# Attention's order of work written out as a list, with single units weighed later and each PSUM bank given by a table

## The chip, the cores and the metric

The kernel runs on the 8 cores of one Trainium2 chip, all with the same program. Batch entry b is computed by cores 2b and 2b+1: both do its whole attention and routing, and each computes one half of the 128 output columns of the experts. The metric is device time in microseconds (us) of the slowest core. A core has five engines with queues of their own: TensorE (PE in the rows, PEld for its weight loads), VectorE (DVE), ScalarE (ACT), GpSimd (POOL) and SyncE (SP), which issues the transfers.

## The reference

One adaLN transformer block: causal attention with 16 heads of 8 columns, then a mixture of 8 experts in which each expert takes the 128 tokens of highest affinity.

```
x: (4, 512, 128)
mod = (silu(c) @ wmod).reshape(4, 6, 1, -1);  sa, ca, ga, sb, cb, gb = its six parts
ga, gb = (2 * (g >= 0) - 1) * maximum(abs(g), 0.25)
h = layernorm(x) * (1 + ca) + sa
q, k, v = heads of h @ Wq.T, rotated by RoPE; h @ Wk.T, rotated; h @ Wv.T
probs = softmax(causal(q @ k.T / sqrt(8)))
x = x + ga * ((probs @ v) @ Wo.T)
h = layernorm(x) * (1 + cb) + sb
affinity = softmax(h @ gate_w.T over 8 experts); top 128 tokens of each expert
x_e = (silu(x_in @ w_gate.T) * (x_in @ w_up.T)) @ w_down.T
x = x + gb * scatter_add(gating * x_e)
```

## The kernel before

**Units.** Attention is cut into 11 units (UNITS, line 44). A unit is a query tile t of 128 tokens with some of four sets of heads: units 0 and 1 are tile 1 with two sets each, unit 2 is tile 0 with all four, units 3 to 6 are tile 2 with one set each, units 7 to 10 tile 3. The 128 rows of the array are used as four row groups of 32 (RT = 4), each with its own four heads, so every step of a unit comes four times, i = 0 to 3, each time with a PSUM bank of its own.

**Steps of a unit u.**
- first_scores(u) (line 666, its matmuls on L642, the causal mask added on L646): scores with queries as rows, into banks ("max", u, i).
- take_maxima (L1071, VectorE): the row maxima of one such bank, which frees it.
- turn_maxima(u) (L696): turns the maxima to lie along columns, into one bank ("turn", u).
- place_maxima(u) (L1080, VectorE): adds them into a spare row of q_sets, so that the second scores come out with the maximum taken off.
- second_scores(u) (line 672, L661): scores with keys as rows, into banks ("exp", u, i). They wait for place_maxima(u).
- exponentiate(u, i) (L491, ScalarE): probs from one such bank, which frees it. probs has four buffers, so unit u + 4 waits until unit u was weighed.
- mask_unit(u) (L356, GpSimd): zeroes probs above the diagonal.
- weigh(w, units) (L720): probs times values for a group of units (WEIGHED, line 49; from unit 3 on a group has two units), into bank ("out", w). The products with the diagonal tile wait for the mask. copy_out(w) (L499, ScalarE) reads it.

**What follows the attention**, for a group g of query tiles (GROUPS: tiles 0 and 1, tile 2, tile 3), in finish(name, g): "heads" (L751) turns the output, norm_output (VectorE) divides by the sums, "normed" (L756) turns it back, copy_normed (ScalarE) reads it, "project" (L761) applies Wo, add_residual and centre (VectorE) give the centred x, "centred" (L766) turns it, copy_turned (ScalarE) reads it, "route" (L771) gives the logits, then take_logits (VectorE), soften (ScalarE, L519) and take_affinity (VectorE). "gates" computes the gates ga and gb and, in the same bank, the modulation sb and cb (L610); "shift" the part of the logits that comes from sb; "warm" is a number of dummy products. After the last group the ranks of expert 0 are counted, and then the experts run one after another, to the end.

**What sets the order.** Each engine runs its own list in order. TensorE's is a loop over s: second_scores(s), first_scores(s + 2), turn_maxima(s + 1), then a weighing from WEIGH_AFTER and small steps from FINISH_AFTER; after it the last unit is weighed, and the steps of TAIL follow. VectorE's and ScalarE's loops over s are written to fit. Banks are given out by score_uses: it lists the uses in TensorE's order, and use number n gets bank n mod 8. A use waits (when_free) until all earlier uses of its bank have been read; full and free are counting semaphores of each bank.

**Transfers.** SyncE loads the weights of expert e in two halves of 320 KB. The first waits for the mask of unit e, the second until the bank ("turn", e + 2) was read.

Of the kernel before, what the change touches and what calls it, by code (L numbers as in the profile page):

```python
# [22 lines left out]
B, S, D = 4, 512, 128  # L23
# [9 lines left out]
RT = 4  # L33
# [16 lines left out]
WEIGH_AFTER = {1: 0, 2: 1, 3: 2, 5: 3, 7: 4, 9: 5, 10: 6}  # L50
# [3 lines left out]
FINISH_AFTER = {1: [("gates", 0)], 3: [("shift", 0)], 4: [("heads", 0)], 5: [("normed", 0)], 6: [("project", 0)],  # L54
                8: [("centred", 0), ("heads", 1)], 9: [("route", 0), ("normed", 1)], 10: [("project", 1), ("warm", 0)]}
TAIL = [("warm", 1), ("heads", 2), ("centred", 1), ("warm", 2), ("normed", 2), ("route", 1), ("warm", 3), ("project", 2),
        ("warm", 4), ("spread", 0), ("centred", 2), ("warm", 5), ("route", 2), ("count", 0), ("warm", 6)]

DUMMIES = (5, 2, 2, 2, 3, 2, 5)
# [15 lines left out]
def score_uses():  # L75

    order = [("modulation", 0), ("xn", 0), ("xn", 1)]
    order += [(n, half) for half in range(2) for n in ("k", "k_turned", "q", "q_turned")]
    order += [("max", 0, i) for i in range(RT)] + [("v", 0)] + [("max", 1, i) for i in range(RT)] + [("turn", 0)]
    for s in range(N_UNITS):  # L80
        order += [("exp", s, i) for i in range(RT)]
        if s + 2 < N_UNITS:
            order += [("max", s + 2, i) for i in range(RT)]
        if s + 1 < N_UNITS:
            order.append(("turn", s + 1))
        if s in WEIGH_AFTER:
            order.append(("out", WEIGH_AFTER[s]))
        order += FINISH_AFTER.get(s, [])
    return order + TAIL
# [37 lines left out]
def build(nc, x, small, wmod, attn_w, expert_w, rope, bits, out):  # L127
    with ExitStack() as ctx:
# [109 lines left out]
        late_steps, late_sets = sem("late_steps"), sem("late_sets")  # L238
        masked = sem("masked")
# [70 lines left out]
        def _(pool):  # L310
# [76 lines left out]
            for u in range(N_UNITS):  # L387
                mask_unit(u)
                if u == 2:
# [3 lines left out]
                    pool.wait_ge(mod_ready, 3)  # L393
                    pool.tensor_scalar(gate_scaled[:, :], gate_sb, modulate[:, 1, 1:2], None, ALU.mult).then_inc(scaled_ready, 1)
# [42 lines left out]
        def _(act):  # L437
# [97 lines left out]
            for s in range(N_UNITS):  # L535
                if s - 1 in WEIGH_AFTER and s - 1 < N_UNITS - 1:
                    copy_out(WEIGH_AFTER[s - 1])
                if s == 6:
                    copy_normed(0)
                if s == 9:  # L540
                    copy_turned(0)
                if s == 10:
                    copy_normed(1)
                for i in range(RT):
                    exponentiate(s, i)
                    if i == 3 and s == 9:
                        first_part(0)
                    if i == 1 and s == 10:
                        soften(0)
# [47 lines left out]
        def _(pe):  # L597
# [103 lines left out]
            def weigh(w, units):  # L701
# [22 lines left out]
                if units[-1] == WEIGHED[w][-1]:  # L724
                    last.then_inc(full[k], 1)
# [4 lines left out]
            def finish(name, g):  # L730
# [3 lines left out]
                if name == "gates":  # L734
# [3 lines left out]
                    for half in range(2):  # L738
                        pe.matmul(bank[half * HALF:(half + 1) * HALF, k, D:D + 1], wmod_sb[:, 5 * D:5 * D + HALF], sc[:, :],
                                  start=True, stop=True)  # L740
                    last = modulation(1, k, D + 2)
                elif name == "shift":
                    pe.wait_ge(mod_ready, 3)
# [73 lines left out]
            for s in range(N_UNITS):  # L817
                second_scores(s)
                if s + 2 < N_UNITS:
                    if UNITS[s + 2][0] == 2:  # L820
                        pe.wait_ge(late_sets, 6)
                    first_scores(s + 2)
                if s + 1 < N_UNITS:
                    turn_maxima(s + 1)
                if s == N_UNITS - 1:
                    weigh(len(WEIGHED) - 1, WEIGHED[-1][:1])
                elif s in WEIGH_AFTER:
                    weigh(WEIGH_AFTER[s], WEIGHED[WEIGH_AFTER[s]])
                for name, g in FINISH_AFTER.get(s, []):
                    finish(name, g)  # L830
            weigh(len(WEIGHED) - 1, WEIGHED[-1][1:])
            for name, g in TAIL:
                finish(name, g)
# [155 lines left out]
        def _(dve):  # L989
# [62 lines left out]
            def take_gates():  # L1052
# [4 lines left out]
                take_modulation(1, k, D + 2).then_inc(mod_ready, 1)  # L1057
# [6 lines left out]
                                         op0=ALU.add, op1=ALU.mult).then_inc(gate_steps, 1)  # L1064

# [69 lines left out]
            for i in range(RT):  # L1135
                take_maxima(0, i)
            take_maxima(1, 0)
            place_maxima(0)
            for i in range(1, RT):
                take_maxima(1, i)  # L1140
# [186 lines left out]
```

## Time and profile before

| | us |
|---|---|
| median of 3 runs | 121.47 |
| lowest and highest | 120.95, 122.19 |
| profiled execution, its own time | 121.13 |
| its span (slowest core, core 7) | 119.4 |
| spans of the eight cores | 117.3 to 119.4 |
| busy, core 7: TensorE | 103.3 (87%) |
| weight loads | 84.8 (71%) |
| VectorE | 78.4 (66%) |
| ScalarE | 53.9 (45%) |
| GpSimd | 33.6 (28%) |

The span runs from the first to the last instruction of a core; the rest of the execution's time lies outside it. The engines work at the same time, so the busy times don't add up to the span. A busy time counts every moment in which at least one instruction is in flight, also one that advances slowly. The chain of waits is read backwards from the last instruction: each piece is what the next one waited for, and "issue" is time for which nothing that the profile shows was waited for. An L and a number is the line of the kernel; a matmul in fp32 shows as two records, so the 16 matmuls of one second_scores are 32 records.

### The profile page before, as it was taken

Reading aid. Unit: us, or ns where it says so; the run is one execution under the profiler, and the core shown is the slowest. Engines: PE = TensorE matmul, PEld = TensorE weight load, DVE = VectorE, ACT = ScalarE, POOL = GpSimd, SP = SyncE. Lnnn points to the kernel's source line nnn. Section 1 sums busy time; section 2 is a strip of 40 time slices with the busy share of each in tenths; the row PEclk is TensorE's granted clock in tenths of the full one; section 3 lists DMA queues with packets and bytes.
Section 4 is the critical chain, followed back from the end, with each engine's and each line's share of the span. In section 5 each row is a group of like instructions: output and inputs, shape, how many; then the busy total and the mean of one; then the engine's idle time right before and its main releaser. Section 6 shows DMA issues by size and latency. Waiting matters only on the chain.

```text
span 119.4 us, 4463 instructions; the slowest of 8 cores (117.3 to 119.4 us)
## 1 busy us (share of the span) xinstructions
PE 103.3 (87%) x1816; PEld 84.8 (71%) x1816; DVE 78.4 (66%) x273; ACT 53.9 (45%) x124; POOL 33.6 (28%) x86
## 2 busy tenths in 40 slices
PE   0389997899999989996999775799999999999980
PEld 0357786678978757785688543379899998999950
DVE  5846489368765935994651538796987987978331
ACT  4533746552663525261756733734522433333410
POOL 6230490304083220212314253700123033033210
PEclk9999999999999999999999999999999999999998
DMA  3981000031735865557030000000000000000001
GB/s 84 232 203 53 0 5 3 5 110 13 217 110 160 203 190 125 123 206 225 9 109 0 0 5 0 0 0 5 3 0 5 0 0 5 0 5 0 3 0 49
DMA packets 3764, 7.37 MB, mean 62 GB/s; under 512 B 544, under 2 KB 1056, under 8 KB 3744
## 3 DMA queue, kind: packets, MB, share of 16 engines
q1 hardware_dynamic: 3600, 7.07, 21.6%
q8 instruction: 15, 0.25, 1.0%
q14 instruction: 5, 0.04, 0.1%
q10 hardware_dynamic: 144, 0.01, 0.1%
HBM read 6.95 MB, written 0.13 MB: 59 GB/s over the span
## 4 chain that ended last, share of the span: by engine, by line
PE 71%; DVE 16%; issue 5%; ACT 4%; POOL 1%; DVEq 0%; ACTq 0%
PE bank L661 10%; PE bank L642 8%; PE bank L720 7%; PE bank L924 7%; PE bank L912 6%; DVE maxima L1071 6%; PE bank L631 5%; PE bank L884 4%; PE bank L696 4%; PE bank L646 3%; PE bank L938 3%; PE bank L954 3%; ACT probs L491 2%; PE bank L797 2%; PE bank L854 2%
## 5 line engine op out<-in xcount | busy, mean ns | idle before, releaser
L1071 DVE TENSOR_REDUCE maxima<-bank 128x1 f32<-128x384 f32 (+3 forms) x44 | 26.1, 637 | 14.6 <-PE bank L646 14.6
L491 ACT ACTIVATE probs<-bank 128x512 f32<-128x512 f32 (+1 forms) x44 | 21.1, 564 | 16.1 <-PE bank L661 16.1
L356 POOL TENSOR_SCALAR_AFFINE_SELECT probs<-probs 128x512 f32<-128x512 f32 x16 | 9.9, 635 | 38.1 <-ACT probs L491 33.8
L661 PE MATMUL bank<-q_sets,k_kinds 32*128 32x128 f32 x320 | 15.7, 287 | 2.5 <-issue 1.1
L661 PEld LDWEIGHTS bank<-q_sets,k_kinds 32*128 32x128 f32 x320 | 13.0, 185 | 4.9 <-issue 2.5
L642 PE MATMUL bank<-k_kinds,q_sets 32*128 32x256 f32 (+3 forms) x128 | 14.8, 450 | 0.1
L1215 DVE SCALAR_TENSOR_TENSOR beats<-bank,affinity,later 128x512 bf16<-128x512 f32 (+3 forms) x28 | 13.7, 546 | 0.0
L720 PE MATMUL bank<-probs,v_sb 128*32 128x128 f32 x320 | 10.4, 274 | 0.9 <-ACT probs L491 0.8
L720 PEld LDWEIGHTS bank<-probs,v_sb 128*32 128x32 f32 x320 | 8.5, 110 | 1.8 <-issue 1.4
L572 ACT ACTIVATE x_exp<-bank,modulate 128x128 f32<-128x128 f32 x8 | 3.7, 458 | 13.5 <-PE bank L884 13.5
L428 POOL CAST y_parts<-y 128x64 bf16<-128x64 f32 x7 | 1.7, 236 | 26.8 <-DVE y L1260 26.8
L912 PE MATMUL bank<-x_exp,weights 128*128 128x128 f32 x64 | 9.2, 286 | 0.0
L924 PE MATMUL bank<-x_exp,weights 128*128 128x128 f32 x64 | 9.1, 286 | 0.0
L642 PEld LDWEIGHTS bank<-k_kinds,q_sets 32*128 32x128 f32 x128 | 7.8, 185 | 1.8 <-DVE maxima L1071 0.6
L646 PEld LDWEIGHTS bank<-bits_sb 32*128 32x128 bf16 x256 | 6.4, 92 | 3.3 <-issue 2.0
L924 PEld LDWEIGHTS bank<-x_exp,weights 128*128 128x128 f32 x64 | 7.8, 191 | 1.4 <-issue 1.4
L1251 DVE TENSOR_TENSOR inner<-bank,silu 128x512 f32<-128x512 f32 (+1 forms) x9 | 5.7, 632 | 4.5 <-PE bank L924 4.5
L912 PEld LDWEIGHTS bank<-x_exp,weights 128*128 128x128 f32 x64 | 7.7, 191 | 0.5
L591 ACT ACTIVATE silu<-bank 128x512 f32<-128x512 f32 (+1 forms) x9 | 4.9, 550 | 6.6 <-PE bank L912 6.6
L646 PE MATMUL bank<-bits_sb 32*128 32x32 bf16 (+3 forms) x256 | 7.1, 194 | 0.6 <-issue 0.6
L884 PE MATMUL bank<-onehot,xn_parts 128*128 128x128 bf16 x96 | 6.7, 219 | 0.0
L884 PEld LDWEIGHTS bank<-onehot,xn_parts 128*128 128x128 bf16 x96 | 6.0, 98 | 0.3 <-issue 0.2
(153 smaller groups left out, 175.6 us busy)
## 6 DMA issues: line engine op xcount, KB each, us to landing
weights<-in_expert_w SPq DMA_DIRECT2D x16, 320.0 KB, 3.6
rope_sb<-in_rope SPq DMA_DIRECT2D x2, 256.0 KB, 5.5
x_sb<-in_x SPq DMA_DIRECT2D x1, 256.0 KB, 2.8
attn_sb<-in_attn_w SPq DMA_DIRECT2D x1, 256.0 KB, 4.8
wmod_sb<-in_wmod SPq DMA_DIRECT2D x1, 256.0 KB, 6.2
wmod_sb<-in_wmod SPq DMA_DIRECT2D x1, 128.0 KB, 2.8
attn_sb<-in_attn_w SPq DMA_DIRECT2D x1, 128.0 KB, 5.3
out_x<-result SPq DMA_DIRECT2D x1, 128.0 KB, 2.0
```

The lines of the kernel that those rows point to most:

```text
L356: last = pool.affine_select(out=w, in_=w, compare_op=ALU.is_ge, fill=0.0, base=0, pattern=[[0, RT], [1, 128]], channel_multiplier=-1)
L491: act.activation(probs[:, u % 4, i, 0:width(u)], bank[:, bank_of("exp", u, i), 0:width(u)], ACT.Exp, scale=SCALE).then_inc(free[bank_of("e ...
L631: pe.matmul(bank[:, bank_of(name, half), 0:S // 2], attn_sb[:, m, :], h_t[:, columns], start=True, stop=True).then_inc(full[bank_of(name, ...
L642: last = pe.matmul(at[:, n, :], q_sets[rt, j, t * 128:(t + 1) * 128], k_kinds[rt, j // 2, 0:128 * (t + 1)], start=(n == 0), stop=False)
L646: last = pe.matmul(at[:, slot, 128 * t + 32 * c:128 * (t + 1)], shifted[rt, 96 - 32 * c:224 - 32 * c], causal[rt, 0:128 - 32 * c], start=F ...
L661: last = pe.matmul(at[:, slot, kt * 128:(kt + 1) * 128], k_kinds[rt, j // 2, kt * 128:(kt + 1) * 128], q_sets[rt, j, t * 128:(t + 1) * 128 ...
L720: last = pe.matmul(bank[rows(i), k, column:column + 128], v_sb[:, kt, SETS * i + j, :], probs[:, u % 4, i, at:at + 128], start=(u == WEIGH ...
L884: last = pe.matmul(bank[:, 2, 0:SLOTS], xn_parts[:, t, n, :], onehot[:, e % 2, t, :], start=(t == 0 and n == 0), stop=(t == T - 1 and n == ...
L912: last = pe.matmul(tiles_of(to)[:, k, :], weights[:, e, k * 128:(k + 1) * 128], x_exp[:, e % 2, :], start=True, stop=True)
L924: last = pe.matmul(tiles_of(to)[:, k, :], weights[:, e, INNER + k * 128:INNER + (k + 1) * 128], x_exp[:, e % 2, :], start=True, stop=True)
L1071: dve.tensor_reduce(maxima[:, u % 2, first:first + 120 * (len(sets) - 1) + 1:120], score_bank("max", u, i), AX.X, ALU.max).then_inc(free[b ...
L1215: last = dve.scalar_tensor_tensor(out=beats[:, e % 2, t, 0:width], in0=bank[:, 0, t * 128:S], scalar=affinity[:, t, e:e + 1], in1=later[:, ...
```

## The change

- WEIGH_AFTER, FINISH_AFTER, TAIL and score_uses are gone. The order of the three engines is written out as plain calls.
- BANKS is a table of all uses in TensorE's order, each with the bank for every i. It is no longer a rotation.
- first_scores runs up to four units ahead of second_scores (before: two).
- The groups of two units are weighed one unit at a time with other work between; ScalarE then waits for first_weighed before it writes over the probs of a group's first unit.
- The late modulation (sb, cb) has a step and a bank of its own, "late", ahead of "gates". The small steps stand at other places.
- GpSimd computes wo_gated and gate_scaled after the mask of unit 1, not of unit 2.

Code and computation of each step stay the same, and so does everything behind the attention.

```diff
-WEIGH_AFTER = {1: 0, 2: 1, 3: 2, 5: 3, 7: 4, 9: 5, 10: 6}
+BANKS = [
+    ("modulation", 0, "0"), ("xn", 0, "1"), ("xn", 1, "2"),
...
+    ("max", 0, "3456"), ("v", 0, "7"), ("max", 1, "0123"), ("turn", 0, "4"), ("max", 2, "7560"),
+    ("exp", 0, "1243"), ("late", 0, "7"), ("turn", 1, "5"), ("gates", 0, "6"), ("max", 3, "1720"),
...
-for number, name in enumerate(score_uses()):
-    USES[name] = (number % ROTATING, TOTAL[number % ROTATING])
-    TOTAL[number % ROTATING] += 1
+for name, number, banks in BANKS:
+    for i, k in enumerate(banks):
+        USES[(name, number, i) if len(banks) > 1 else (name, number)] = (int(k), TOTAL[int(k)])
+        TOTAL[int(k)] += 1
...
                     earlier = [w for w, units in enumerate(WEIGHED) if u - 4 in units][0]
-                    when_full(act, "out", earlier)
+                    if u - 4 == WEIGHED[earlier][-1]:
+                        when_full(act, "out", earlier)
+                    else:
+                        act.wait_ge(first_weighed, earlier - 2)
...
-                if units[-1] == WEIGHED[w][-1]:
-                    last.then_inc(full[k], 1)
+                last.then_inc(full[k] if units[-1] == WEIGHED[w][-1] else first_weighed, 1)
```

TensorE's list in the early and middle rounds, as it is written now:

```diff
+            first_scores(2)
+            second_scores(0)
+            finish("late", 0)
+            turn_maxima(1)
+            finish("gates", 0)
+            pe.wait_ge(late_sets, 6)
+            first_scores(3)
+            second_scores(1)
+            turn_maxima(2)
+            first_scores(4)
+            second_scores(2)
+            finish("shift", 0)
+            weigh(0, (0,))
+            first_scores(5)
+            first_scores(6)
+            weigh(1, (1,))
+            turn_maxima(3)
+            turn_maxima(4)
+            turn_maxima(5)
+            first_scores(7)
+            second_scores(3)
+            weigh(2, (2,))
+            second_scores(4)
+            turn_maxima(6)
+            finish("heads", 0)
+            second_scores(5)
+            first_scores(8)
+            weigh(3, (3,))
+            second_scores(6)
+            turn_maxima(7)
+            weigh(3, (4,))
+            first_scores(9)
+            second_scores(7)
+            finish("normed", 0)
+            turn_maxima(8)
+            weigh(4, (5,))
+            first_scores(10)
+            weigh(4, (6,))
+            second_scores(8)
+            turn_maxima(9)
+            finish("project", 0)
+            turn_maxima(10)
+            second_scores(9)
...
```

**TensorE, end of attention.** Before, from the turn of unit 10's maxima on: the weighing of the pair 7 and 8 (x32) stands between second_scores(9) and second_scores(10), and that of unit 9 (x16) with project 1 and five dummies between second_scores(10) and the last weighing.

```order
L696 MATMUL bank<-ident,maxima 32x128 x4
L720 MATMUL bank<-probs,v_sb 32x128 x32
L771 MATMUL bank<-gate_scaled,x_turned 128x8 x2
L756 MATMUL bank<-ident,o_norm 128x128
L661 MATMUL bank<-q_sets,k_kinds 128x128 x16
L720 MATMUL bank<-probs,v_sb 32x128 x16
L761 MATMUL bank<-wo_gated,o_t 128x128
L776 MATMUL bank<-ident_b 128x256 x5
L720 MATMUL bank<-probs,v_sb 32x128 x16
```

Now, from the weighing of unit 7 on (L677 are second scores, L736 weighings, L768 heads, L773 normed, L783 centred, L788 route, L778 project, L793 dummies):

```order
L736 MATMUL bank<-probs,v_sb 32x128 x16
L768 MATMUL bank<-ident,o_raw 128x128 x2
L677 MATMUL bank<-q_sets,k_kinds 128x128 x16
L736 MATMUL bank<-probs,v_sb 32x128 x16
L773 MATMUL bank<-ident,o_norm 128x128
L783 MATMUL bank<-ident,x_centred 128x128 x2
L736 MATMUL bank<-probs,v_sb 32x128 x16
L788 MATMUL bank<-gate_scaled,x_turned 128x8 x2
L778 MATMUL bank<-wo_gated,o_t 128x128
L793 MATMUL bank<-ident_b 128x256 x5
L736 MATMUL bank<-probs,v_sb 32x128 x16
```

Two weighings and four short steps now stand between the second scores of unit 10 and the last weighing; the weighing of unit 7 alone stands ahead of them.

**VectorE, start.** Before, the first placement (the addition into q_sets of two sets) follows five reductions:

```order
L1071 TENSOR_REDUCE maxima<-bank 128x2 x5
L1080 TENSOR_TENSOR q_sets<-q_sets,bank 128x2x128
L1071 TENSOR_REDUCE maxima<-bank 128x2 x3
L1071 TENSOR_REDUCE maxima<-bank 128x4
L1080 TENSOR_TENSOR q_sets<-q_sets,bank 128x2x128
L1071 TENSOR_REDUCE maxima<-bank 128x4 x3
```

Now it follows seven, and the late modulation (L1093, L1094) is taken between the reductions of unit 2:

```order
L1149 TENSOR_REDUCE maxima<-bank 128x2 x7
L1158 TENSOR_TENSOR q_sets<-q_sets,bank 128x2x128
L1149 TENSOR_REDUCE maxima<-bank 128x2
L1149 TENSOR_REDUCE maxima<-bank 128x4 x3
L1093 COPY modulate<-bank 128x1
L1094 TENSOR_SCALAR modulate<-bank 128x1
L1149 TENSOR_REDUCE maxima<-bank 128x4
L1158 TENSOR_TENSOR q_sets<-q_sets,bank 128x2x128
```

The placement of unit 0, for which its second scores wait, has moved behind two more reductions.

**VectorE, before the last unit.** Now the residual and the centring of group 0 (L1175 to L1189) stand between the placements of unit 9 and unit 10:

```order
L1149 TENSOR_REDUCE maxima<-bank 128x1 x5
L1158 TENSOR_TENSOR q_sets<-q_sets,bank 128x128
L1175 TENSOR_TENSOR x<-bank,x_sb 128x256
L1182 BN_STATS stats<-x 128x6 x2
L1185 BN_AGGR moments<-stats 128x2 x2
L1187 TENSOR_SCALAR var<-moments 128x2
L1189 TENSOR_SCALAR x_centred<-x,moments 128x128 x2
L1158 TENSOR_TENSOR q_sets<-q_sets,bank 128x128
```

Before, they stood ahead of the first reduction of unit 9, and the placement of unit 10 followed only norm_output:

```order
L1071 TENSOR_REDUCE maxima<-bank 128x1 x3
L1088 RECIPROCAL recip<-bank 128x16
L1090 TENSOR_TENSOR o_norm<-bank,recip 128x128
L1080 TENSOR_TENSOR q_sets<-q_sets,bank 128x128
L1120 SCALAR_TENSOR_TENSOR logits<-bank,rstd,logit_shift 128x8 x2
```

## Rows read from the trace of the kernel before

**Rows 1.** which cores: span and mean granted TensorE clock of two cores
```profile
core 6: 117.6 us, clock 0.983
core 7: 119.4 us, clock 0.996
```

**Rows 2.** windows, core 7: stretch, length, each engine's busy (instructions), clock, DMA
```profile
19.25:66.40 47.15, 44.38 (x1042) 35.84 (x1043) 29.18 (x71) 23.76 (x58) 11.86 (x20) 1.00 0.42 115
```

**Rows 3.** chain of waits, core 7: start us, us, what; blocks that ran undisturbed
```profile
27.83 0.87 PE bank L720 x32
...
29.87 1.10 PE bank L661 x32
...
30.97 0.68 PE bank L642 x8
...
31.65 0.31 PE bank L646 x15
...
31.96 0.36 PE bank L696 x8
...
36.84 0.32 PE bank L744 x2
...
37.15 0.88 PE bank L661 x24
...
44.21 1.32 PE bank L720 x48
...
46.82 0.89 PE bank L642 x6
...
47.71 0.22 PE bank L646 x14
...
48.32 0.64 PE bank L761 x4
...
61.49 1.75 PE bank L720 x64
```

**Rows 4.** chain of waits, core 7: after unit 10's second scores
```profile
65.06 1.08 ACT probs L491 x2
66.14 0.56 ACT soft L519 x4
66.70 0.98 ACT probs L491 x2
67.68 0.14 issue
67.81 1.18 PE bank L720 x32
```

**Rows 5.** chain of waits, core 7: pieces without a releaser inside the loop
```profile
42.97 0.56 issue
...
54.39 1.10 issue
```

**Rows 6.** timeline of core 6, TensorE: its last weighing
```profile
65.28 1.14 PE L720 MATMUL bank<-probs,v_sb 128*32 128x128 f32 x32 [0.80 <-ACT probs L491]
```

**Rows 7.** timeline, core 7, VectorE, ScalarE, GpSimd: start, us, what, [idle before]
```profile
19.14 1.88 DVE L1071 TENSOR_REDUCE maxima<-bank 128x2 f32<-128x512 f32 x3
...
28.50 1.48 DVE L1071 TENSOR_REDUCE maxima<-bank 128x1 f32<-128x384 f32 x3
...
20.60 2.06 ACT L491 ACTIVATE probs<-bank 128x512 f32<-128x512 f32 x4 [0.94 <-PE bank L661]
...
58.81 0.63 POOL L356 TENSOR_SCALAR_AFFINE_SELECT probs<-probs 128x512 f32<-128x512 f32 x1 [4.34 <-DVE q_sets L1080]
```

**Rows 8.** windows: core 0 (two), then core 4; clock ahead of DMA share
```profile
40.00:66.00 26.00, 24.65 (x523) 19.39 (x520) 15.96 (x43) 14.35 (x37) 5.30 (x9) 1.00 0.42 119
...
73.00:77.00 4.00, 3.90 (x23) 2.00 (x24) 2.29 (x14) 2.36 (x6) 2.26 (x8) 0.57 0.00 0
...
73.00:77.00 4.00, 3.14 (x22) 1.64 (x22) 3.12 (x19) 2.93 (x8) 2.96 (x10) 1.00 0.00 0
```

More of the change, by code:

```diff
@@ L49 @@
 WEIGHED = [(0,), (1,), (2,), (3, 4), (5, 6), (7, 8), (9, 10)]
-WEIGH_AFTER = {1: 0, 2: 1, 3: 2, 5: 3, 7: 4, 9: 5, 10: 6}
 OUT_OF_GROUP = (0, 3, 5, 7)
[L54 to L57, printed above, removed]
 DUMMIES = (5, 2, 2, 2, 3, 2, 5)
+BANKS = [
[17 rows of a table added]
+]
 ROTATING = 8
@@ L533, in second_part, with exponentials @@
                 act.copy(xn_parts[:, tiles, 1, :], xn_rest[:, tiles, :]).then_inc(xpart2, 1)
[L535 to L549, printed above, removed]
+            def exponentials(u, first=0, end=RT):
+                for i in range(first, end):
+                    exponentiate(u, i)
+            exponentials(0)
+            exponentials(1)
+            exponentials(2)
+            copy_out(0)
+            copy_out(1)
+            exponentials(3)
+            copy_out(2)
+            exponentials(4)
+            exponentials(5)
+            exponentials(6)
+            copy_out(3)
+            exponentials(7, 0, 1)
+            copy_normed(0)
+            exponentials(7, 1, 4)
+            copy_out(4)
+            exponentials(8)
+            exponentials(9)
+            first_part(0)
+            exponentials(10, 0, 3)
+            copy_turned(0)
+            exponentials(10, 3, 4)
+            copy_normed(1)
+            soften(0)
+            copy_out(5)
             second_part(0)
@@ L738, in finish @@
                     for half in range(2):
-                        pe.matmul(bank[half * HALF:(half + 1) * HALF, k, D:D + 1], wmod_sb[:, 5 * D:5 * D + HALF], sc[:, :],
-                                  start=True, stop=True)
-                    last = modulation(1, k, D + 2)
+                        last = pe.matmul(bank[half * HALF:(half + 1) * HALF, k, D:D + 1], wmod_sb[:, 5 * D:5 * D + HALF],
+                                         sc[:, :], start=True, stop=True)
+                elif name == "late":
+                    pe.wait_ge(in_mod_late, 16)
+                    last = modulation(1, k, 0)
                 elif name == "shift":
-                    pe.wait_ge(mod_ready, 3)
+                    when_read(pe, "late", 0)
                     last = pe.matmul(bank[:, k, 0:E], modulate[:, 1, 0:1].to_broadcast([128, 128]), gate_sb,
@@ L816, in _ @@
             turn_maxima(0)
[L817 to L830, printed above, removed]
@@ new lines, in _ @@
+            first_scores(9)
[10 more added lines that the diff above has]
+            second_scores(9)
+            weigh(5, (7,))
+            finish("heads", 1)
+            second_scores(10)
+            weigh(5, (8,))
+            finish("normed", 1)
@@ new lines, in _ @@
+            finish("centred", 0)
+            weigh(6, (9,))
+            finish("route", 0)
+            finish("project", 1)
+            finish("warm", 0)
+            weigh(6, (10,))
+            finish("warm", 1)
+            finish("heads", 2)
+            finish("centred", 1)
+            finish("warm", 2)
+            finish("normed", 2)
+            finish("route", 1)
+            finish("warm", 3)
+            finish("project", 2)
+            finish("warm", 4)
+            finish("spread", 0)
@@ L835, in turn_halves @@
+            finish("centred", 2)
+            finish("warm", 5)
+            finish("route", 2)
+            finish("count", 0)
+            finish("warm", 6)
             def turn_halves():
@@ L1064, in take_gates, with take_late, take_shift @@
                                          op0=ALU.add, op1=ALU.mult).then_inc(gate_steps, 1)
+            def take_late():
+                when_full(dve, "late", 0)
+                take_modulation(1, bank_of("late", 0), 0).then_inc(free[bank_of("late", 0)], 1)
+            def take_shift():
+                when_full(dve, "shift", 0)
+                dve.tensor_copy(logit_shift[:, :], bank[:, bank_of("shift", 0), 0:E]).then_inc(free[bank_of("shift", 0)], 1)
             def take_maxima(u, i):
```

87 lines of the change are left out of this document (40 added, 47 removed), and 14 rows, old and new, of the table BANKS.

## The prediction

> **What bounds the kernel now.** I first read which core is slowest and how long the last part of each takes. Core 7 sets the span, 119.4 us, at a mean granted clock of 0.996 [rows 1]. The timed execution around this profile took 121.13 us, so 1.7 us lie outside the span; the median of the runs shown is 121.47 us. The sum below is made against 121.13.
>
> Then the windows by stage. From 19.25 to 66.40 TensorE has work in flight for 44.4 of 47.2 us, and no other engine is near that: VectorE 29.2, ScalarE 23.8, GpSimd 11.9 [rows 2]. A reader could stop there and say that TensorE is full. It isn't: matmul durations overlap, so a matmul that waits behind a blocked bank still counts. The chain of waits gives a better measure, since its pieces follow each other without overlap. From it I take a price for each block that the attention loop is made of, where the block ran undisturbed [rows 3]:
> - second scores: 1.10 for a unit with 32 records, 0.88 for one with 24. Seven and four of them: 11.2 us.
> - first scores: 0.68 + 0.31 for a unit of query tile 2, 0.89 + 0.22 for tile 3, four each, 8.4; unit 2 has 32 fp32 records (like the 1.10 row) and 64 masking records (four times the 0.22 row), 2.0. Together 10.4.
> - turned maxima: 0.36 per set, 14 sets after unit 0: 5.0.
> - weighing: 0.87 for each of three units of the first tiles, 1.32 for each of two pairs of tile 2, 1.75 for each of two pairs of tile 3: 8.8.
> - the short products between (gates, late modulation, shift, heads, normed, project, centred, route, dummies), twelve between 0.32 and 0.64, at 0.45: 5.4.
>
> That is 40.8 us of work. Before, the stretch from the first second_scores (19.3) to the end of the last weighing (67.81 + 1.18 = 69.0) [rows 4] is 49.7 us. So 8.9 us are lost in it on core 7. Where they are:
> - 1.66 us in two pieces with no releaser, 0.56 at 42.97 and 1.10 at 54.39 [rows 5]. Nothing in the program is waited for there; core 6, which has its last weighing at 65.28 [rows 6] instead of 67.81, has no such pieces. I read them as late arrivals of instructions while expert weights are landing.
> - about 1.4 us before the last weighing. After unit 10's second scores the chain is not on TensorE: two exponentials, then 0.56 of softmax activations that stand between them, two more exponentials (1.08 + 0.56 + 0.98), and 0.14 to the last weighing [rows 4]. TensorE has only project 1 and five dummies for that time.
> - the other 6 us in small pieces: a block waits for a bank whose reader is behind, in the fixed rotation over eight banks.
>
> After the last weighing nothing is changed by the edit: on core 7 from 67.81 to 119.4, 51.6 us [rows 1, 4].
>
> **The change, part by part.** No arithmetic is added; one increment (first_weighed) costs nothing of note, and the late modulation only gets its own bank. What changes is order and banks. I walk TensorE's new list on core 7's clock, a block starting at the later of the end of the one before and the read that frees its bank. The readers' prices: a reduction of 512 columns 0.60 (0.46 of 384, from 1.48 for three), an exponential of 512 columns 0.5 (0.4 for 384, in proportion), a mask 0.63 [rows 7].
>
> *Start.* VectorE now does three reductions of unit 1 ahead of place_maxima(0), not one, so this ends at 20.1, not 19.2. TensorE is given first_scores(2) meanwhile (18.8 to 20.7), so the first second_scores begin at 20.75, 1.5 later than before. That costs nothing while TensorE is busy, but ScalarE begins 1.5 later too, which is paid back only if it isn't the bound later. At 23.8 of 47 us busy it isn't.
>
> *Early rounds.* Ends in my walk: second 0 at 21.9, turn 1 23.1, gates 23.75, first 3 24.75, second 1 25.9, turn 2 26.9, first 4 27.9, second 2 29.1 (0.1 for bank 6), shift and weigh 0 30.3, first 5 31.2, first 6 32.5 (it waits 0.3 for bank 2, until copy_out(0) has followed the four exponentials of unit 2), weigh 1 and turns 3, 4, 5 34.45, first 7 36.1 (0.45 for bank 3: turn 4 is placed only after three reductions of unit 6), second 3 36.9, weigh 2 37.9. VectorE is the one that lags here.
>
> *Middle.* Weighing one unit at a time puts a block of 0.7 to 0.9 us between scores, where TensorE would wait for ScalarE. Ends: second 4 38.7, heads 0 39.7, second 5 40.5, first 8 41.8, second 6 43.3, weigh 4 44.3, first 9 45.5, second 7 46.6, weigh 5 48.05, first 10 49.3, weigh 6 50.0, second 8 51.1, project 0 52.1, second 9 53.55. No wait above 0.1, but about ten handovers with under 0.2 to spare.
>
> *End.* place_maxima(10) now stands behind add_residual(0) and centre(0), eight small VectorE operations, which I put at 0.25 each, 2 us (between 0.14 for one of the four softmax records [rows 4] and 0.6 for a reduction [rows 7]); weigh 7 and heads 1 cover it, and second 10 ends at 55.95. ScalarE reads it by 58.8, with copy_turned(0) between, and the mask is done at 59.5. TensorE has in that time weigh 8, normed 1, centred 0, weigh 9, route 0, project 1 (waits 0.25 for copy_normed(1)) and the dummies, to 60.1. So the 1.4 us stall is gone: the masks are no longer last, and soften(0) stands behind the exponentials. The last weighing ends at 61.1. If weigh 8 and 9 did not cover it, the stall would be back at up to 1.4.
>
> *Transfers.* SyncE's triggers hang on masked and on the turn banks. They come closer together: the halves of experts 1 and 2 start within 1 us around 34.5, as turns 3, 4, 5 are placed in a row. Weights are needed only in the expert stage, so their lateness costs nothing; what they can hit is instruction arrival.
>
> *Sum.* Bare walk: 61.1 against 69.0, -7.9. Ten tight handovers at 0.1 (the chain shows 0.14 where one engine hands over to the next [rows 4]): +1.0. Late instructions, for which the rows give 0 (core 6) to 1.66 (core 7): I take 1.1, nearer to the slowest core since it is the slowest that counts. This gives -5.8 for core 7, 115.3. But then another core may be last. Cores 0 and 6 run a spell at half the clock in the thin stretch after attention: core 0 was granted 0.57 on average from 73 to 77, where core 4 had 1.00 [rows 8], and core 6 needs 52.3 us from its last weighing to the end [rows 1, 6] against 51.6 of core 7. That is +0.7 where such a core is last: **116.0 us**.
>
> *A rule weighed.* On core 0 the granted clock is 1.00, the 2.4 GHz level, through 40 to 66 with TensorE at work for 24.65 of 26 us [rows 8]. The Trainium skill, "TensorE: Matmul & The Clock Gate", section "Seeing it yourself", says that a die is taken to 13/16 of the clock once three of its cores run dense matmuls. By the row nothing changes; by the rule the new, denser attention would be slowed. The trace has not shown it at a density only some 10% lower.
>
> **Rivals.**
> - *Half the gain* (117.5 to 120.2). For: the walk is tight, and one late reader passes its lateness to the next bank, since every bank is written into the table; the reads that TensorE waits for stand in queues in order. Four or five handovers of 0.5 instead of 0.1 give +2, and instruction arrivals at 1.7 another 0.6: 118.5. Against: TensorE's list has slack for the readers after each wait.
> - *No change* (120.2 to 122.4). The late start (1.5) is not made up, and the new waits of first 6 and first 7 grow to one or two microseconds each because VectorE, with fourteen reductions and one placement from 25 on, falls behind: 6 us of the 7.9 gone. Against: VectorE has 18 us free in this stretch.
> - *Slower, by instruction arrival.* Place: TensorE's stream, about eight times in the loop, now with transfers of three weight halves queued at once. Price 0.56 to 1.10 each [rows 5]. It decides when six or seven of the eight come late by 1.1: the 7.9 are used up with the 1.0 of handovers, and the time is 121 to 122.5. Against: only two were late before at the same total of bytes.
> - *Slower, by clock.* TensorE is granted less than full clock in the denser attention loop. Each tenth costs 40.8 / 0.9 - 40.8 = 4.5 us; at two tenths less it is 10.2, which is over the gain: 126. The nearest row of a lower clock is core 0's 0.57, in a thin stretch [rows 8]. Against: 1.00 in the dense rows. The Trainium skill's rule above is this mechanism; by its 13/16 the cost would be 9.4.
>
> **How the numbers follow.** Chances: the forecast (113.2 to 117.5) 0.60, half the gain 0.22, no change 0.11, slower by arrival 0.04, slower by clock 0.03. About 1% is what a measurement of this kernel can tell from no change. Faster by over 1% is the first two, 0.82; within 1% 0.11; slower 0.07. The range: its lower end is the bare walk without late instructions or handovers, 121.13 - 7.9 = 113.2; the upper one takes in most of the half-gain case, 119.3.
>
> **What would show it.** Right: the last weighing starts near 62 on the slowest core, with no wait for probs before it; second 0 starts near 20.7; first 6 and first 7 begin with short waits for o_raw and VectorE; the time from the last weighing to the end stays 51.6 to 52.6. Wrong: waits of TensorE for reductions (maxima) or placed maxima (q_sets) above 0.5 us in the middle; more pieces without a releaser than two; a granted clock below 1.00 before 60 us.

## The result, and the profile after

The changed kernel takes 117.37 us (median of 4, 117.22 to 118.50) against 121.47 us. The ratio is 0.968 with a 95% interval of 0.964 to 0.972: faster by 4.1 us. The forecast was 116.0 in a range of 113.2 to 117.5, so 5.1 off 121.13, where 3.7 was measured between the profiled executions (121.13 and 117.47). The result lies 0.13 under the upper end of the range. Of the runs below, one execution of after_half_late (126.35 us) and one of late_dummies (125.56 us) had two cores at a mean granted clock of 0.81 to 0.84 and stand outside the comparisons.

| us, core 7 | before | after |
|---|---|---|
| span | 119.41 | 115.75 |
| first turned maxima start | 18.10 | 18.26 |
| last weighing ends | 68.95 | 65.51 |
| the loop, from one to the other | 50.85 | 47.25 |
| from there to the end | 50.45 | 50.19 |

I call the stretch of the third and fourth lines the loop; it is read off the timelines as the end of the last weighing less the start of the first turned maxima. From here on it serves as the measure, since it can be read on all eight cores of one execution:

| loop, us | core 0 | 1 | 2 | 3 | 4 | 5 | 6 | 7 | median |
|---|---|---|---|---|---|---|---|---|---|
| before | 49.34 | 49.61 | 49.34 | 50.18 | 50.60 | 49.62 | 48.75 | 50.85 | 49.6 |
| after | 46.57 | 45.70 | 45.41 | 45.96 | 46.28 | 45.41 | 45.19 | 47.25 | 45.8 |

The page after: TensorE's busy time is 1 us less (102.4 against 103.3) though its work is the same; that fits with fewer matmuls in flight that wait, since waiting ones count as busy. The granted clock of TensorE is in the upper level in every slice.

```profile
span 115.7 us, 4461 instructions; the slowest of 8 cores (113.2 to 115.7 us)
PE 102.4 (89%) x1816; PEld 81.9 (71%) x1816; DVE 78.1 (67%) x273; ACT 53.6 (46%) x124; POOL 33.9 (29%) x86
...
PEclk9999999999999999999999999999999999999999
...
q8 instruction: 15, 0.25, 0.8%
```

The end of the loop in the chain of waits, core 7 (start, us, what), which answers to [rows 4]. L677 are second scores, L736 weighings, L773 normed, L783 centred, L788 route:

```profile
59.48 1.10 PE bank L677 x32
60.59 1.01 PE bank L736 x32
61.60 0.26 PE bank L773
61.86 0.22 PE bank L783 x2
62.08 1.01 PE bank L736 x32
63.09 0.56 PE bank L788 x4
```

Every piece is TensorE at work: the two pairs of exponentials with the softmax between them are gone from the chain. So is VectorE. In the chain before, it held three stretches of the loop on core 7, together 5.4 us, where TensorE's next step waited until maxima were read or placed:

```profile
18.80 0.42 DVE q_sets L1080
19.22 1.81 DVE maxima L1071 x3
...
22.87 0.69 DVE maxima L1071
23.57 0.35 DVE q_sets L1080
...
57.77 0.69 DVE maxima L1071
58.47 0.19 DVE q_sets L1080
58.66 1.21 DVE maxima L1071 x2
```

After, core 7's chain has no piece of VectorE or ScalarE from 18.26 to the route at 63.09. The timeline of the same core shows the last weighing in a row with the five dummies ahead of it, without idle time in brackets (in [rows 6], core 6 before, it had 0.80):

```profile
63.79 0.71 PE L793 MATMUL bank<-ident_b 128*128 128x256 bf16 x5
64.43 1.08 PE L736 MATMUL bank<-probs,v_sb 128*32 128x128 f32 x32
```

What stands against the walk is in the middle. Two pieces of 0.79 without a releaser, answering to [rows 5], and slow blocks beside them: first scores of unit 9 (L658, L662) from 45.66 to 48.7, 3.0 us where the walk had 1.2, and the weighing of unit 7, 2.06 where it had 0.9.

```profile
45.66 1.05 PE bank L658 x2
46.72 0.79 issue
47.51 0.25 PE bank L658
...
57.05 0.79 PE bank L736 x23
57.84 0.79 issue
58.62 0.49 PE bank L736 x9
```

And the first scores of unit 7 (L658) with the second scores of unit 3 behind them, where the walk had only 0.45 of waiting:

```profile
33.47 0.77 PE bank L712 x24
34.24 1.40 PE bank L658 x6
...
36.66 0.76 PE bank L677 x20
37.43 0.01 issue
37.44 1.08 PE bank L736 x32
38.52 1.23 PE bank L677 x21
```

### The profile page after: what moved, and what is told of

It is laid out like the page before. It is cut to its first block, busy times and chain, and to the rows that moved or that the text cites. A ratio compares the mean times of both kernels' runs of the same rounds, so it can differ in the third digit from the quotient of the medians.

```text
span 115.7 us, 4461 instructions; the slowest of 8 cores (113.2 to 115.7 us)
## 1 busy us (share of the span) xinstructions
PE 102.4 (89%) x1816; PEld 81.9 (71%) x1816; DVE 78.1 (67%) x273; ACT 53.6 (46%) x124; POOL 33.9 (29%) x86
## 4 chain that ended last, share of the span: by engine, by line
PE 76%; DVE 13%; issue 5%; ACT 2%; POOL 1%; DVEq 0%; ACTq 0%
PE bank L677 10%; PE bank L658 9%; PE bank L736 8%; PE bank L993 7%; PE bank L981 6%; PE bank L647 5%; PE bank L712 4%; PE bank L953 4%; PE bank L1007 3%; PE bank L1023 3%; PE bank L662 2%; DVE maxima L1149 2%; PE bank L814 2%; PE bank L923 2%; DVE v_sb L1062 2%
## 5 line engine op out<-in xcount | busy, mean ns | idle before, releaser
L1149 DVE TENSOR_REDUCE maxima<-bank 128x1 f32<-128x384 f32 (+3 forms) x44 | 25.4, 634 | 10.3 <-PE bank L662 10.3
L658 PE MATMUL bank<-k_kinds,q_sets 32*128 32x256 f32 (+3 forms) x128 | 14.2, 461 | 0.8 <-issue 0.8
L677 PE MATMUL bank<-q_sets,k_kinds 32*128 32x128 f32 x320 | 13.5, 284 | 0.0
L677 PEld LDWEIGHTS bank<-q_sets,k_kinds 32*128 32x128 f32 x320 | 11.5, 186 | 1.1 <-issue 1.0
L736 PE MATMUL bank<-probs,v_sb 128*32 128x128 f32 x320 | 11.4, 276 | 0.8 <-issue 0.8
L736 PEld LDWEIGHTS bank<-probs,v_sb 128*32 128x32 f32 x320 | 8.3, 109 | 2.1 <-POOL probs L356 1.1
L658 PEld LDWEIGHTS bank<-k_kinds,q_sets 32*128 32x128 f32 x128 | 6.1, 184 | 4.0 <-issue 3.0
L662 PEld LDWEIGHTS bank<-bits_sb 32*128 32x128 bf16 x256 | 5.2, 92 | 3.3 <-issue 2.4
L647 PE MATMUL bank<-h_t,attn_sb 128*128 128x256 f32 x16 | 6.1, 567 | 0.2 <-ACT h_t L447 0.2
```

Source lines behind the costliest of these rows:

```text
L647: pe.matmul(bank[:, bank_of(name, half), 0:S // 2], attn_sb[:, m, :], h_t[:, columns], start=True, stop=True).then_inc(full[bank_of(name, ...
L658: last = pe.matmul(at[:, n, :], q_sets[rt, j, t * 128:(t + 1) * 128], k_kinds[rt, j // 2, 0:128 * (t + 1)], start=(n == 0), stop=False)
L662: last = pe.matmul(at[:, slot, 128 * t + 32 * c:128 * (t + 1)], shifted[rt, 96 - 32 * c:224 - 32 * c], causal[rt, 0:128 - 32 * c], start=F ...
L677: last = pe.matmul(at[:, slot, kt * 128:(kt + 1) * 128], k_kinds[rt, j // 2, kt * 128:(kt + 1) * 128], q_sets[rt, j, t * 128:(t + 1) * 128 ...
L736: last = pe.matmul(bank[rows(i), k, column:column + 128], v_sb[:, kt, SETS * i + j, :], probs[:, u % 4, i, at:at + 128], start=(u == WEIGH ...
L1149: dve.tensor_reduce(maxima[:, u % 2, first:first + 120 * (len(sets) - 1) + 1:120], score_bank("max", u, i), AX.X, ALU.max).then_inc(free[b ...
```

## The experiments

**Are the missing microseconds late instructions, or handovers of banks?** The first edit takes the weight transfers out of the attention and leaves the rest alone.

```diff
             for e in range(E):
-                sp.wait_ge(masked, e + 1)
+                if e == 0:
+                    sp.wait_ge(masked, N_UNITS)
...
-                when_read(sp, "turn", e + 2)
```

> The kernel after, but no expert weight is requested before the mask of the last unit; the sixteen transfers then start in a row. Theory A (TensorE's instructions arrive late because the weight transfers are in the way, and that is most of what the new loop loses over the walk): the pieces without a releaser (0.79 at 47 and 0.79 at 58 on core 7) vanish on all cores, the stretch from the first turned maxima to the end of the last weighing falls from 45.2 to 47.3 (by core) to 43.5 to 44.5, and the spread over cores goes. Theory B (the loss is in the handovers of banks): that stretch stays within 0.5 of 45.2, its value on the best core. For the whole time: 16 x 320 KB land within about 25 us of 62, each expert's weights ahead of their use, so by A 115.5 to 116.5, by B 117.4; if the weights come too late, waits of TensorE for them and over 118.

Measured: 115.70 us, ratio to the kernel before 0.953 (0.947 to 0.959), below the interval of the kernel after. The loop takes 44.26 to 44.28 us on all eight cores, and TensorE's timelines have no idle piece without a releaser left in it (the chain of core 1 keeps four of 0.02 to 0.23 us; the kernel after has them too). Theory A holds for what the cores differ in. What stays over the walk's 43.0 is 1.26 us on every core. The same edit in the kernel before:

> The kernel before with the same late transfers. It tells how much of the 3.8 us gain of the loop is the order alone. If late instructions cost both kernels the same, the stretch falls from 48.8 to 50.9 to about 48.3 on all cores and the gain of the order alone is 48.3 less that of after_late, about 4.3. If the new order suffers more from them than the old one (it runs TensorE denser), the gain of the order alone is 5 or more. If the new order suffers less, it is 3.5 or less.

Measured: 119.81 us, 0.987 (0.984 to 0.990), the loop 48.72 to 48.75 on all cores. That was the value of core 6 before, the one core without such pieces [rows 6]. So the order alone is worth 48.74 - 44.26 = 4.5 us. The transfers cost the old loop 0.9 (median core) to 2.1 (core 7), the new one 1.6 to 3.0: in these two profiled executions the new order suffers more. The order's own gain, 4.5, is nevertheless nearer the 4.3 forecast for equal cost than the 5 forecast for more, and in the whole times the cost is the same: 121.44 (the kernel before beside these runs) less 119.81 is 1.6, and 117.37 less 115.70 is 1.7. That the denser order suffers more is therefore not shown.

**Do they belong to the instruction stream?** Forty small products ahead of everything move all later instructions 80 places on.

```diff
             pe.wait_ge(ident_ready, 2)
-            warm_up(WARM_UP[0])
+            for _ in range(40):
+                pe.matmul(bank[:, 0, 0:2], ident_b[:, :], ident_b[:, 0:2], start=True, stop=True)
```

> The kernel after with 40 two-column products of the identity added to TensorE's stream while it waits for its first input, so that every later instruction stands 80 instructions further on. Theory (the pieces without a releaser are instructions that come in blocks, and late while weights land): the pieces are again 0.3 to 1.1 long but lie some 80 records earlier in the work, 1 to 2 us before the places at 47 and 58, in other steps than the first scores of unit 9 and the weighing of unit 7. Rival (they belong to the steps themselves, by data or banks): they stay at the same two matmul groups. With neither, the time is that of the kernel after, 117.4.

Measured: 117.84 us in one execution. On all eight cores a piece of 0.49 to 1.89 now lies in the weighing of unit 5, ahead of its last 4 records, and none at the old places (two cores have another of 0.2 at 33). It was forecast at 0.3 to 1.1 in two places on a core; it is one, and up to 1.89. Timeline of its slowest core, core 1 (idle time before the row in brackets):

```profile
48.82 0.85 PE L737 MATMUL bank<-probs,v_sb 128*32 128x128 f32 x20
51.56 0.41 PE L737 MATMUL bank<-probs,v_sb 128*32 128x128 f32 x4 [1.89 <-issue]
```

In the kernel after, core 0 has its pieces in the first scores of unit 9, after 2 records, and in the weighing of unit 6, after 11 (five other cores have one in the weighing of unit 7, after 23, which is 120 records further on):

```profile
46.28 0.71 PE L658 MATMUL bank<-k_kinds,q_sets 32*128 32x512 f32 x3 [0.33 <-issue]
...
51.27 0.62 PE L736 MATMUL bank<-probs,v_sb 128*32 128x128 f32 x11
52.45 0.63 PE L736 MATMUL bank<-probs,v_sb 128*32 128x128 f32 x13 [0.56 <-issue]
```

From the second piece, after 11 records of that weighing, 40 matmuls back (11, the 24 of the first scores of unit 10, 5 of the weighing of unit 5) is the place after record 19 of 24; the shifted kernel has it after 20. So the step doesn't matter and the place in the stream does. Between the two pieces of core 0 lie 22 + 32 + 2 + 8 + 24 + 24 + 11 = 123 records of matmuls, each with a weight load, so some 250 instructions. The Trainium skill, "Runtime: NRT & Kernel Launch", section "Instruction fetch mechanics", says that instructions are fetched in blocks of 16 KiB, 256 instructions; the trace agrees, with 15 transfers of together 0.25 MB on the instruction queue and this distance. It calls crossing a block mostly hidden; with weights in flight the idle pieces at a crossing are 0.2 to 1.9 us here.

That the block itself is late can be read off the same queue. The block for which core 7 waits at 47 was transferred from 45.21 to 46.15, and TensorE went on at 47.51. In after_late the same core's transfer of that block began at 40.80. Counted from the start of the loop that is 27.0 us against 23.3; it took 0.94 and 1.06 us, so it began late and was not slow. The instruction queue of core 7 in the windows 45.1 to 45.3 of the kernel after and 40.7 to 41.0 of after_late (transfers, MB, share):

```profile
q8 instruction: 1, 0.02, 29.3%
...
q8 instruction: 1, 0.02, 22.1%
```

In the kernel after this transfer begins 26.3 to 27.0 us into the loop on cores 0, 4 and 7, which have the piece in the first scores of unit 9, and 24.7 to 25.4 on the five cores that don't. All 30 pieces in the loops of before, after and after_shift end 1.28 to 1.62 us after a transfer of the instruction queue has ended.

**How much traffic does it take?** Experts 0 to 3 as in the kernel after, 4 to 7 behind the last mask.

```diff
-                sp.wait_ge(masked, e + 1)
+                sp.wait_ge(masked, e + 1 if e < E // 2 else N_UNITS)
...
-                when_read(sp, "turn", e + 2)
+                if e < E // 2:
+                    when_read(sp, "turn", e + 2)
```

> The kernel after with the weights of experts 0 to 3 requested as there, those of experts 4 to 7 after the last mask. In the kernel after the requests of experts 4 to 7 begin at about 44 on core 7, and the two pieces without a releaser, at 47 and 58, lie behind that. Theory (late instructions belong to the weights in flight then): no piece after 46, and the stretch on every core between 44.26 (no transfers) and 44.9. Rival (they depend on all the traffic, or on its total): 45.2 to 47.3 as in the kernel after.

Measured: 116.53 us, the loop 44.32 to 45.74. The theory holds for the later pieces, which are gone on all cores, and misses at the earlier one: cores 5 and 7 still show 0.33 at 46.6 and 46.7 and are at 45.74, and cores 0 and 1, at 45.19 and 44.91, lie outside its range too. The weights of experts 0 to 3 reach far enough to hit that block: on all eight cores the transfer of its instructions began between 0.9 us before the last packet of these weights had landed and that moment (core 7: 44.16 and 44.17).

**Which part of the order does it?** From here on the edits are made in the kernels with late transfers, where the loop is the same on all cores within a few hundredths, so that one execution is enough to read an effect of 0.1 us. First the end.

```diff
-            second_scores(10)
             weigh(5, (8,))
+            second_scores(10)
```

> after_late, in which the stretch from the first turned maxima to the end of the last weighing takes 44.26 to 44.28 us on all cores, with the end undone: unit 8 is weighed ahead of the second scores of unit 10. Theory: the exponentials of unit 10 and their mask start 1.0 later and have 1.0 less cover; in after_late the mask ended about 0.6 before the last weighing, so the stretch grows by 0.4 to 0.6, and TensorE waits before route or before the last weighing. Rival: the cover was ample, the stretch stays within 0.1 of 44.26.

Measured: the loop is 45.02 to 45.11, 0.77 more. Timeline of core 1: route (L788) waits for copy_turned, which stands behind three exponentials of unit 10, and the whole rest moves.

```profile
58.59 1.08 PE L736 MATMUL bank<-probs,v_sb 128*32 128x128 f32 x32
60.19 0.58 PE L788 MATMUL bank<-gate_scaled,x_turned 128*128 128x8 f32 x4 [0.51 <-ACT x_turned L515]
```

So 1.0 us of cover was worth 0.77, more than the 0.4 to 0.6 forecast; TensorE waits before route, as the expectation allowed, and not for the mask. The same edit with the transfers as in the kernel after:

> The kernel after with this part undone: unit 8 is weighed ahead of the second scores of unit 10. Theory: of the 3.85 us cover of the masks 1.0 goes, the last weighing waits about 0.5 to 1.0 for the mask, and the time rises to 117.9 to 118.4. Rival: the placement of unit 10's maxima was late, so that weighing 8 fills a gap there; then the time stays at 117.4.

Measured: 117.59 us, ratio 0.968 (0.963 to 0.973), not to be told from the kernel after. The 117.9 to 118.4 forecast did not come. The effect of 0.77 can't be told from what the block arrivals add and take there: the loops of its cores are 45.35 to 46.74, their median 46.4 against 45.8. This is why the later edits were made without transfers.

The other part of the end, alone, in the old order:

```diff
                     exponentiate(s, i)
...
-                    if i == 1 and s == 10:
-                        soften(0)
+            soften(0)
             second_part(0)
```

> before_late, in which the stretch takes 48.72 to 48.75 us on all cores, with one part of the change: the softmax activations of group 0 stand behind the four exponentials of unit 10, not between them. Theory: the chain before the last weighing was two exponentials, 0.56 of softmax, two exponentials, so the stretch falls by 0.56 to 48.18. Rival: the mask or something else is next in line and it falls by less than 0.2.

Measured: the loop 48.17 to 48.20, so 0.55 less for the 0.56 us of softmax that stood in the chain [rows 4], as forecast.

The split weighing put into the old order did not work:

```diff
                 if s == N_UNITS - 1:
+                    weigh(5, (8,))
                     weigh(len(WEIGHED) - 1, WEIGHED[-1][:1])
+                elif s == 9:
+                    weigh(5, (7,))
...
-                if s - 1 in WEIGH_AFTER and s - 1 < N_UNITS - 1:
+                if s - 1 in WEIGH_AFTER and s - 1 < 9:
...
+            copy_out(5)
             second_part(0)
```

> The kernel before with one part of the change alone: of the pair 7 and 8 unit 8 is weighed after the second scores of unit 10, not before them, so that 0.9 us more stands between them and the last weighing, where 1.4 us are lost to exponentials. Theory: the exponentials of unit 10 start 0.9 earlier and the last weighing with them; the stretch shortens by 0.9 and the time falls to 120.6. Rival: softening between the exponentials then waits for its logits or for the stalls to move ahead of the second scores of unit 10, and the time stays at 121.4.

Measured: 121.16 us, 1.000 (0.996 to 1.004). ScalarE can copy the pair's output only behind the exponentials now, and in the fixed rotation project 1 gets a bank for which that copy is waited for. Timeline of core 7 (L762 is project, L721 weighing):

```profile
62.30 1.95 PE L721 MATMUL bank<-probs,v_sb 128*32 128x128 f32 x64
65.06 0.49 PE L762 MATMUL bank<-wo_gated,o_t 128*128 128x128 f32 x2 [0.81 <-ACT o_raw L499]
```

The stall has only moved, from exponentials to a bank. In the changed kernel project 1 has bank 4 and the copy of that pair comes after the softmax without anyone waiting for it. That the table is what lets the split weighing pay there is my reading; no run has the new order with the old rotation.

**Look-ahead.** One step of it undone, banks kept:

```diff
-            first_scores(7)
             second_scores(3)
+            first_scores(7)
```

> after_late with one step less of look-ahead: the first scores of unit 7 come behind the second scores of unit 3, not ahead of them (both keep their banks). Theory (running ahead fills the time in which VectorE reads unit 6): the second scores of unit 3 wait for the last bank of unit 6 about 1.3 us, of which the 0.4 that the first scores of unit 7 now wait come back, so the stretch grows by 0.5 to 1.3 from 44.26. Rival (VectorE's queue sets these rounds in either order): within 0.2 of 44.26.

Measured: the loop is 45.67 to 45.69, 1.42 more, just over the range of 0.5 to 1.3. Waits of TensorE between 30 and 45, core 1 (us, times, longest):

```profile
PE bank L677 <- DVE maxima L1149: 1.1, 1, 1.1
PE bank L736 <- DVE maxima L1149: 0.8, 1, 0.8
```

The first is the wait foretold, 1.1 for the last bank of unit 6. The second was not: the weighing of unit 2 has the bank of unit 7's maxima, which are now read later. Here the step that runs ahead is worth more than its own cover, since the next bank depends on it.

**The start.** The placement of unit 0 where it was before the change:

```diff
-            maxima_of(1, 0, 3)
+            maxima_of(1, 0, 1)
             place_maxima(0)
-            maxima_of(1, 3, 4)
+            maxima_of(1, 1, 4)
```

> after_late with the placement of unit 0's maxima after one reduction of unit 1, as before the change, not after three. The prediction put the later start of the first second scores at nothing, since TensorE has the first scores of unit 2 to do. If so, the stretch stays within 0.1 of 44.26. Rival: VectorE's start is on the path, since everything behind it moves; then it falls, or rises, by 0.3 or more.

Measured: the loop is 44.65 on all cores, 0.39 more. The late placement, which the prediction put at nothing, gains: the second scores of unit 0 need banks that the reductions of unit 1 free, so reductions first is the better order there. Core 7 shows the place: the second scores of unit 0 begin at the same point of the loop in both kernels and end 0.38 later with the early placement, and everything behind them stays 0.38 behind.

The four single edits give 0.55, 0.77, 1.42 and 0.39 us. They were made in different kernels, so that they need not add up; if they did, it would be 3.1 of the 4.5. The single weighings in the middle and the table by itself were not tested.

**A version that beats both.** In after_late some cores fell to the lower level of TensorE's clock in the thin stretch behind the loop. More dummies there:

```diff
-DUMMIES = (5, 2, 2, 2, 3, 2, 5)
+DUMMIES = (5, 3, 3, 3, 4, 3, 8)
```

> after_late with nine more dummy products in the thin stretch behind the attention (DUMMIES 5, 3, 3, 3, 4, 3, 8). In after_late the time from the last weighing's end to the end of the core is 50.3 with a mean granted clock of 1.00 and 50.9 to 52.0 with 0.993 to 0.970. If more work keeps the clock at its upper level there, all cores need 50.3 to 50.6 and the time falls by 0.5 to 115.2; if the dummies only lengthen the chain they stand in, the stretch behind grows by 0.1 to 0.1 times nine, up to 116.5.

(The expectation says nine more; 29 less 21 is eight.) Measured: 114.76 us, 0.948 (0.945 to 0.951), the lowest median of all. Its interval overlaps that of after_late (0.947 to 0.959), and the gain over it, 0.9, was forecast at 0.5. Windows of core 2, the slowest of after_late, first in after_late and then in late_dummies (columns as in [rows 2]: the clock is ahead of the share of the transfers):

```profile
61.50:70.00 8.50, 6.94 (x69) 4.13 (x70) 5.62 (x29) 3.99 (x19) 4.09 (x9) 0.85 0.72 197
70.00:78.00 8.00, 8.00 (x67) 5.97 (x68) 5.29 (x29) 3.83 (x8) 1.33 (x6) 0.73 0.99 313
```

```profile
61.50:70.00 8.50, 6.99 (x68) 4.42 (x57) 6.06 (x32) 4.21 (x15) 4.67 (x11) 1.00 0.97 284
70.00:78.00 8.00, 7.63 (x102) 6.28 (x101) 6.59 (x33) 4.04 (x10) 0.73 (x3) 1.00 0.97 309
```

From the loop's end to the end of the core, after_late has 50.3 to 52.0 us by core, late_dummies 50.2 to 50.7. No core's mean clock is below 0.994 in any of its four compared executions, where after_late goes down to 0.970. Against the kernel after, which is 117.37, the two edits together give 2.6 us.

## Why the prediction was right, point by point

- **What bounds the kernel.** TensorE's list and what it waits for: shown, since changing the order alone takes 4.5 us off the loop. Nothing behind the loop changed (50.45 and 50.19 on core 7; 51.6 to 52.6 was forecast from the start of the last weighing, and it is 51.3). Two readings missed. The 6 us lost to readers that are behind were said to lie in small pieces; for the most part they are the three stretches of VectorE in the chain above, of which 4.9 us fall into the stretch that was summed. And the last weighing was to start near 62 on the slowest core, which was 64.43 (the other cores 61.66 to 62.97).
- **The walk.** Its bare 43.0 us (18.1 to 61.1) stands against 44.26 measured without transfers: 1.26 for the handovers, where 1.0 was taken. On core 7 of the kernel after it was within 0.4 of the trace up to the turns of units 3 to 5 (34.24 against 34.45), though the wait of 0.3 in the first scores of unit 6 doesn't show there. From there to the end of the second scores of unit 4 the trace needs 5.5 us where the walk has 4.25, behind the first scores of unit 7. So the surplus isn't ten equal tenths but comes almost whole in one place, the one where the walk itself had its longest wait; that the sum was close is in part luck.
- **The start.** Second scores of unit 0 at 20.5 (20.75 in the walk): right in its time, but the later placement was priced at nothing where late_place_early shows that it gains 0.39.
- **The end.** The stall of 1.4 is gone: right. Two parts were measured: 0.55 for the softmax in the old order and 0.77 for the later weighing of unit 8 in the new one. The gap of "weigh 8 and 9 don't cover it" was priced at up to 1.4; half of that came with unit 8 alone moved.
- **Late instructions.** This is the term of the sum that was mis-sized. It was taken at 1.1, with 0 to 1.66 as bounds from the two pieces without a releaser. Core 7 lost 47.25 - 44.26 = 3.0 us, and it had lost 50.85 - 48.73 = 2.1 before. The pieces are only the visible part. Up to the first scores of unit 9 core 7 of the kernel after keeps step with core 7 of after_late within 0.03 us; behind them it is 1.9 late and behind the weighing of unit 7 3.0, while the pieces show 0.79 each. The rest of a late block hides in matmul records that are in flight meanwhile, such as the two of 1.05 us together at 45.66. The bound should have come from core 7 against core 6 over the whole loop (50.85 - 48.75 = 2.1, all there in the trace of before), not from the two rows.
- **A core with a spell at the lower clock being last** (+0.7): missed in the profiled execution, whose last core was core 7 with a mean clock of 0.998, by its loop. In the three others the last core had 0.971 to 0.985. In the profiled one the 0.7 that wasn't needed covered part of the 1.9 missing for late instructions; by the same sum without it (115.3), the miss is 2.1 and not 1.5 us. That the time stayed in the range owes something to that.
- The sum with the measured terms, core 7: -7.9 + 1.3 for handovers + 3.0 for late instructions + 0.16 for the later start is -3.4, as the timelines show (68.95 to 65.51).
- **Rivals.** Half the gain is the nearest (its range began at 117.5), and the way to it was the larger arrival of instructions, 1.9 more than assumed; it had allowed 0.6. No change: VectorE falling behind was seen, but in one place. Slower by arrival: the mechanism is shown, but it cost 3.0 us on core 7 where some 7 were needed. Slower by clock: it did not come. The granted clock is 1.00 in the whole loop on all eight cores of the profiled execution, at the new density. The 13/16 of the Trainium skill, "TensorE: Matmul & The Clock Gate", section "Seeing it yourself", is not seen in it.

## What to carry to other kernels

Price an order by walking the list with bank and reader, and then look for the surplus first at the place where the walk has its longest wait, as here. An effect under a microsecond is best read where nothing disturbs the stream: with transfers moved away, eight cores agree within 0.1 us, and each part of a change can be told from one execution. Large transfers that are not needed soon are better kept away from the densest instruction stream: moving them took 1.7 us off this kernel and 1.6 off the one before.

## What was not expected of the hardware

- Blocks of some 250 instructions of TensorE arrive late when weights land: 0.2 to 1.9 us at a time, at places that lie a block apart in the stream, on some cores and not on others, and never in the loop without transfers. The transfer of the block begins late (on core 7 by 3.6 us) and takes no longer; TensorE goes on 1.3 to 1.6 us after it has ended.
- Half the transfers moved away took the later places off on all cores; the earlier one stayed on two cores, where the kernel after has it on three.
- With eight dummies more the clock stayed at its upper level behind the loop, to 82 us on every core of the profiled execution of late_dummies, where up to 0.27 of it had been missing from a stretch of 8 us on core 2, and did not lengthen the chain (50.3 and 50.2 us on the best core).
